# Graph attention in two layers: the chain block's gather of layer 0 moved from sixth to eighth place in a tile

### Which function is being tuned?

```python
# x 8192x128 f32, adj 8192x8192 int32 (about 0.2% ones, so some 16 neighbours a row)
def layer0(x, ks, adj):
    scores = leaky_relu(einsum('nd,md->nm', x, ks), 0.2)
    attn = softmax(where(adj > 0, scores, -9e15), axis=1)
    return einsum('nm,md->nd', attn, ks)

def layer1(h, adj, W, a):          # 4 heads of 32
    Wh = (h @ W).reshape(N, H, D)
    e = leaky_relu(s_src[:, None, :] + s_dst[None, :, :], 0.2)   # from Wh and a
    attn = softmax(where(adj[:, :, None] > 0, e, -9e15), axis=1)
    return elu(einsum('ijh,jhd->ihd', attn, Wh).reshape(N, H * D))

x = layernorm(x + layer0(x, ks, adj))
x = layernorm(x + layer1(x, adj, W, a))
```

### What was edited?

In every tile of layer 0 but the first, the chain block's gather is issued ahead of primary gather 7 instead of primary gather 5. The waits, semaphores, buffers and groups (EARLY = 4, MIDDLE = 11) stay.

```diff
-CHAIN_AT = 5
+CHAIN_AT = 7
```

### What did one profiled run look like?

How to read it: one execution, slowest core, us unless ns; L and a number is a source line. 1 busy time by engine, 2 the same in 40 slices (tenths; PEclk the granted TensorE clock), 3 DMA queues, 4 the chain that set the end, 5 groups by cost and what they waited for, 6 DMA issues and landing times.

```text
span 2866.4 us, 39993 instructions
## 1 busy us (share of the span) xinstructions
PE 1834.2 (64%) x10050; PEld 1578.9 (55%) x10050; DVE 1838.6 (64%) x10856; ACT 1055.0 (37%) x2247; POOL 2090.2 (73%) x2187
## 2 busy tenths in 40 slices
PE   4788888888888888888744444444444444444444
PEld 2666667776677667667634444444444444444444
DVE  5788888878878887888734455455455455455454
ACT  4566666666666666666420000000000000000000
POOL 3777777777777777777747777777777777777775
PEclk7777877777777877777756666666666666666666
DMA  8766776767667767766212222222222222222222
GB/s 311 263 241 243 255 256 241 252 247 260 233 250 255 254 237 261 251 245 245 75 35 57 57 58 57 56 58 57 57 57 57 57 58 56 57 58 57 57 58 46
DMA packets 116554, 428.79 MB, mean 150 GB/s; under 512 B 40032, under 2 KB 64864, under 8 KB 99712
## 3 DMA queue, kind: packets, MB, share of 16 engines
q1 hardware_dynamic: 46656, 281.37, 26.1%
q0 software_dynamic: 69696, 145.11, 20.4%
HBM read 417.79 MB, written 8.52 MB: 149 GB/s over the span
## 4 chain that ended last, share of the span: by engine, by line
POOL 41%; issue 19%; DVE 17%; DMA 11%; PE 6%; ACT 5%; DVEq 0%; POOLq 0%; SPq 0%; ACTq 0%
POOL keys L592 22%; POOL keys L549 12%; DMA keys<-in_L_gnn_ks_dram,idx_all 8%; PE ps_y L1462 3%; POOL keys L587 3%; ACT weighed L669 2%; DVE prod L973 2%; DMA keys<-wh_rows,idx_all 2%; POOL keys L556 2%; POOL weighed L574 2%; DMA adj_sb<-in_adj_dram 1%; DVE cand L810 1%; DVE keys L1167 1%; DVE prod L991 1%; PE ps_score L1316 1%
## 5 line engine op out<-in xcount | busy, mean ns | idle before, releaser
L549 POOL DMA_INDIRECT keys<-in_L_gnn_ks_dram,idx_all x896 | 860.7, 961 | 305.7 <-issue 267.3
L592 POOL DMA_INDIRECT keys<-wh_rows,idx_all x896 | 857.1, 957 | 273.1 <-issue 266.4
L1462 PE MATMUL ps_y<-keys,ident 128*128 128x128 f32 x1764 | 350.2, 388 | 325.2 <-DVE weighed L1197 325.2
L1462 PEld LDWEIGHTS ps_y<-keys,ident 128*128 128x128 f32 x1764 | 338.0, 299 | 341.2 <-DVE weighed L1197 341.2
L610 ACT ACTIVATE hit<-adj_sb 128x8192 bf16<-128x8192 int32 x63 | 442.4, 7022 | 27.2 <-DMA adj_sb<-in_adj_dram 27.2
L1437 PE MATMUL ps_score<-prob,to_spill 128*128 128x104 f32 x512 | 130.3, 435 | 427.9 <-ACT prob L718 427.9
L1147 DVE TENSOR_TENSOR e<-keys,src_all 128x56 f32<-128x56 f32 x64 | 16.0, 250 | 563.0 <-DMA keys<-wh_rows,idx_all 563.0
L1437 PEld LDWEIGHTS ps_score<-prob,to_spill 128*128 128x128 f32 x512 | 114.0, 328 | 438.9 <-ACT prob L718 438.9
L1364 PE MATMUL ps_y<-weighed,ident 128*128 128x128 f32 x1764 | 322.2, 365 | 4.9 <-ACT weighed L675 4.9
L1364 PEld LDWEIGHTS ps_y<-weighed,ident 128*128 128x128 f32 x1764 | 310.9, 277 | 22.6 <-ACT weighed L675 22.0
L714 ACT ACTIVATE to_row<-ps_toT 128x512 f32<-128x512 f32 x64 | 38.2, 597 | 749.4 <-PE ps_toT L1351 749.4
(11 more groups left out here) (173 smaller groups left out, 3796.8 us busy)
## 6 DMA issues: line engine op xcount, KB each, us to landing
adj_sb<-in_adj_dram SPq DMA_DIRECT2D x126, 2048.0 KB
keys<-in_L_gnn_ks_dram,idx_all POOLq DMA_INDIRECT x1088
keys<-wh_rows,idx_all POOLq DMA_INDIRECT x1024, 2.6
wh_rows<-wh_sb SPq DMA_DIRECT2D x64, 66.0 KB
adj_sb<-in_adj_dram SPq DMA_DIRECT2D x4, 1024.0 KB, 9.6
x_sb<-in_x_dram SPq DMA_DIRECT2D x64, 64.0 KB
out_dram<-x SPq DMA_DIRECT2D x64, 64.0 KB, 1.9
weighed<-wh_rows,idx_all POOLq DMA_INDIRECT x64, 2.7
```

Source lines behind the costliest of these rows:

```text
L549: pool.indirect_dma_start(out=keys[:, b, s, 0:D], out_offset=None, in_=ks, in_offset=bass.IndirectOffsetOnAxis(ap=idx_all[:, t, s:s + 1], ...
L592: pool.indirect_dma_start(out=keys[:, b, s, :], out_offset=None, in_=wh_dram, in_offset=bass.IndirectOffsetOnAxis(ap=idx_all[:, t, s:s + 1 ...
L1462: mm(ps_y[:, 0:D], ident[:, :], keys[:, b, s, 0:D], start=(s == 0), stop=False)
```

### What were the times without the change?

| | |
|---|---|
| time, median of 3 runs | 2864.23 us (2862.25 to 2871.17) |
| profiled execution, its own time | 2868.14 us |
| its span | 2866.4 us |
| GpSimd, VectorE busy | 2090.2 us (73%), 1838.6 us (64%) |
| TensorE, ScalarE busy | 1834.2 us (64%), 1055.0 us (37%) |
| layer 0's primary gathers (L549), x896 | 860.7 us busy, 961 ns of one, 305.7 us idle before them |
| chain that ended last, largest shares | GpSimd 41%, issue 19%, VectorE 17%, DMA 11% |

### Did it help?

Run time went up by 0.82%.

With the chain gather in eighth place the kernel takes 2888.08 us (median of 4 runs, 2885.5 to 2897.1), beside 2865.46 us for the kernel before in the same runs: a ratio of 1.0082, 95% interval 1.0068 to 1.0097. It is slower by 0.8%. Forecast was 2851 us, faster; the time lies above the range.

A forecast was written before the change was run, and what follows sets the result against it. The prediction took layer 0 to be bound by GpSimd issuing gathers. From 2864 us it took 23 us for the removed wait and added 10 us given back: about 2851 us, 8 times in 10 between 2837 and 2870 us.

The forecast's parts named there:

- GpSimd bounds layer 0: Layer 0: GpSimd issuing 17 gathers makes some 21.4 us of the tile's 21.9 us.
- its wait for the spill list can be removed by a later place: Chain gather on GpSimd: two places later clears the loop, removing nearly all 21 us of waiting, some 23 over all tiles.
- The spill dots would wait some 0.7 us in each tile: VectorE, spill dots of the tile before: chain gather starts 5.0 us ahead, lands in 6.22, so some 0.7 us wait.
- 9 to 12 us would be given back through the weighing that opens the next tile's gathers: Weighing ahead of the next tile's gathers: later dots cost GpSimd 0.2 us a tile, 9 to 12 us in all.
- VectorE has room: VectorE waits 134.6 us for early gathers; the lengthened loop, 25.8 us, still fits in 26.4.
- The way named for the other side: Chain block landing in 7 us or more in most tiles holds first gathers: 2888 us; slower by over 0.3%: 0.15.
- Layer 1 is untouched: Layer 1: the change leaves it as it is.

### Why was the prediction wrong?

The main cause of the measured outcome: moved two places later, the chain block's gather often goes out while the adjacency loads fill the DMA engines, lands up to 8.2 us later, and the spill dots of the tile before must wait for it, in 26 of 58 tiles and for 2.25 us on average (1.7 us beyond the overhead of every tile). The delay goes on through scores, softmax and weighing to GpSimd, which may not begin a tile's gathers before, and GpSimd bounds layer 0. With that one dependence left out (the dots and the weighing read the tile's own chain buffer, and nothing waits for the next tile's) and the gather still in eighth place, the kernel took 2851.8 us, 19.1 us less than before; with it, 2888.08 us, 22.6 us more. So the wait costs 42 us there, more than twice what the later place gains without it.

Point by point:

- GpSimd bounds layer 0, and its wait for the spill list can be removed by a later place, for some 23 us: right in mechanism, a little large. The wait, 28.1 us in 24 of 58 tiles, vanished; with the dependence left out in both kernels, the eighth place is 16.7 us faster than the sixth.
- The spill dots would wait some 0.7 us in each tile: this is the step that failed. It used one landing, 6.22 us, of another gather at another moment, for the chain gather in every tile. After the change the landings run from 2.5 to 8.2 us, 4.8 us on average. A wait takes the late ones in full and gets nothing back for the early ones: 26 tiles waited 1.7 us beyond the overhead, up to 3.2 us, and 31 not at all. The mean, 0.8 us a tile, came close to 0.7 by luck.
- 9 to 12 us would be given back through the weighing that opens the next tile's gathers, 0.2 us a tile: the right path, but the term that the failed step mis-sized, and it turned the sign. It measured 38 us in the trace, in 22 tiles, of the 45 us that the dots waited; between runs the whole dependence cost 42 us. In the kernel before, the weighing had between 0 and 2.8 us of room ahead of GpSimd, 1.1 us on average. The same 0.7 us in every tile would mostly have vanished in it: set against the room of each tile before, it comes to 0.16 us a tile, an estimate, near the 0.2 us of the prediction. Waits of 1.7 us on average, up to 3.2 us, do not vanish in it.
- VectorE has room, since it waits 134.6 us for early gathers: the room was there and was partly used (93.8 us after), but it is the wrong room. It stands ahead of the lists, at the start of the turn; the wait for the block comes after it, in the same turn, and delays the scores whatever VectorE had spare earlier.
- The way named for the other side, a block that takes 7 us or more in most tiles, every first gather held back, a tile of 22.3 us and 2888 us in all: the time and the mean tile (22.3 us) are what came, through the weighing as named, but the pattern was not. Only 15 of 58 landings took 7 us or more and 22 tiles stalled, each for longer. That the total is the same is in part luck. Stalled and free tiles often alternated: after a stall the two halves of the next adjacency load went out 9.2 to 12.0 us apart, the chain gather fell into the gap and landed in 2.5 to 3.3 us, and no two stalled tiles followed each other. That this alternation sustains itself was read from the trace and not tested.
- Layer 1 is untouched: right, 857.4 and 857.1 us for its primary gathers.

Why the block lands late was tested in part. With the first half of each adjacency load issued only after the chain gather had landed, all landings in eighth place took 2.4 to 3.3 us and the dots waited once. With the loads as they were, the late landings (6.1 to 8.2 us) were those of the 25 gathers issued within 0.62 us of a first half, of 58. With the gather one place earlier, 1.25 us sooner, it went out at least 1.2 us ahead of the first half in every tile, the dots waited in one tile only, and the kernel took 2855.08 us, 0.6% less than before. So the place does not do it alone; it does so together with the load. What stays open is the time in eighth place with the landings short and the loads on time: holding the load cost 96 us by itself in sixth place, so that kernel gives no answer.

### What carries over to other kernels?

When an operation that somebody waits for on each side is moved, write down both margins, and take for a DMA's landing the worst that its new moment allows, not one example: look what else fills the DMA engines just then. Here one place, 1.25 us, was enough to end a wait of 0.9 us on average (beyond issue); one place gave 0.6% and two lost 0.8%. A mean of small waits hides a sign: what reaches the bounding engine is what each wait has beyond the room in its tile. Here the room was 0 to 2.8 us, so an even 0.7 us would have cost little, and 26 waits of 1.7 us with 31 of none cost 38 us. Read the room from the trace, and count the late cases one by one.

### What did the runs show that I had not expected?

- A gather of 128 rows of 512 bytes takes 2.5 to 8.2 us from issue to landing in one kernel; 8.2 us at a DMA share of 1.01 (356 GB/s over 838 to 850 us), 2.6 us in a gap between loads. With the first half of the load held until the gather had landed, the longest was 3.3 us.
- The first half of the adjacency load looked as if it could wait, as its second half is held for spill gathers anyway (253.6 us in 58 tiles after the change). Holding it for a gather cost 96 us in sixth place. The kernel issues the second half only once the first has landed, so a late first half makes both late.
